# Three destination nodes to a product instead of two, in the building of a graph's adjacency matrix

## The chip, the cores and the metric

One core of one Trainium2 chip. The metric is the time of the whole program on the device in microseconds (us). Of the kernel before there are three timed runs and one profiled execution.

## What is computed

A graph of N = 6250 nodes with 128 features and E = 200000 weighted edges `(src, dst)`, sorted by `dst`. Two GraphSAGE layers come first; each takes the weighted mean of the neighbours' rows, a linear map of node and mean, and a ReLU:

```python
msgs = x[dst] * w[:, None]
agg = segment_sum(msgs, src, N)
neigh = agg / maximum(segment_sum(w, src, N), 1e-12)[:, None]
h = relu(concatenate([x, neigh], axis=1) @ W.T + b)
```

The result is normalized by row, added to `x` and layer-normalized. A relational layer follows: for each edge the source's row goes through a matrix mixed from 8 bases by the edge's type (32 types) and is summed at `dst`; then bias, ReLU, residual, layer norm.

## The kernel before

**Three stages.** (1) A dense adjacency matrix A is built in HBM: A[dst, src] is the sum of the weights of the edges between the two, 6272 x 6272 in f32 (N padded to 49 blocks of 128). (2) Both SAGE layers are products with A, read back row block by row block, four column passes a layer (392 loads at line 605, products at line 1230). (3) The relational layer gathers rows of the first part's result by edge. The change touches stage 1, and stage 2 only in its last row block.

**Before the loop** every edge gets a record of three numbers: a key for its row (`dst` and `src >> 7`), `src & 127`, and its weight. VectorE makes the first two from tiles of 128 x 1664 edges (lines 1421 to 1424). To find the first edge of every window of WIN = 2 destination nodes, it counts heads of tiles below each window's first node, one pass of 1563 columns for 128 windows (line 1432, 11 passes; ScalarE does 14 of them with Sign, line 812); GpSimd gathers one row of 128 `dst` values for each of the 3136 windows in 25 indirect DMAs (line 706), and VectorE counts again in those (line 1450). Then GpSimd gathers for each window the records of the 128 edges from its first one on (line 714, one DMA for 128 windows). TensorE transposes keys, columns and weights (line 1082) and ScalarE copies them out (line 826), so that a window is a column of 128 edges.

**The loop** of stage 1 goes over 196 batches of BATCH = 16 windows, 8 batches to a block of 128 windows. A window's product is `S1.T @ S2` over its 128 edges: S1 (128 x 98) marks an edge's row key and holds the weight, S2 (128 x 128) marks `src & 127`; edges that belong to later windows match no key. The result, 98 x 128, is two whole rows of A. The work is dealt out by hand:

- VectorE (DVE) marks the keys of 11 of 16 S1 (line 1505), all 16 S2 (line 1507), and weights 3 S1 (line 1510).
- ScalarE (ACT) weights 8 S1 (line 844) and copies the products out of PSUM, 8 windows to an eviction (line 860).
- GpSimd (POOL) makes 5 S1 whole, each in one instruction (line 732).
- TensorE (PE) makes the products (line 1118; the trace has two records for each f32 product), in groups of 8.
- SyncE (SP) stores a batch of 784 KB (line 591): one packet for each of 98 partitions x 16 windows, 512 bytes long. The staging area holds three batches.

S1 and S2 hold two batches: VectorE and GpSimd may begin batch n when the products of batch n-2 are done (semaphore `windows_multiplied`). A product waits for its S1 and S2, and group g for the eviction of group g-2 (`windows_evicted`). Once a block VectorE also makes keys (1482) and copies places (1490), TensorE transposes keys and edge tiles (1082, 1093), and in the first two blocks VectorE counts for later windows (1450).

**Stage 2** begins when the last batch is stored.

## Time and profile before

| | us |
|---|---|
| runs of the kernel before | 3975.82, 3979.74, 3988.26 |
| median | 3979.74 |
| the profiled execution's own time | 3971.91 |
| its span in the trace | 3970.1 |
| stage 1's products, first and last start | 61.5 to 868.2 |

| busy in the whole span | us | share |
|---|---|---|
| TensorE matmul | 3381.4 | 85% |
| TensorE weight load | 2262.4 | 57% |
| VectorE | 2447.5 | 62% |
| ScalarE | 1350.9 | 34% |
| GpSimd | 2381.3 | 60% |

The shares are means over three stages with different limits, and say little of stage 1; the page's slices show that there all four engines are busy, and in the later stages ScalarE hardly at all. The profiled execution's own time is 0.2% under the median.

### The profile page before, as it was taken

How to read it: one execution, taken by the hardware profiler on the slowest of the kernel's cores; microseconds unless marked ns; L12 is line 12 of the kernel's file. 1: busy time of each engine (PE TensorE's matmuls, PEld its weight loads, DVE VectorE, ACT ScalarE, POOL GpSimd, SP SyncE). 2: the span in 40 equal slices, each digit the busy share in tenths (PEclk: the TensorE clock that was granted, in tenths of full speed). 3: DMA queues.
4: the chain of work that ended last, by engine and by line, in shares of the span. 5: the costliest groups of instructions: out<-in, count | busy, mean ns of one | idle time of the engine just before them, and what ended most of it. 6: DMA issues, size and time to landing. Idle time of an engine off the chain costs nothing.

```text
span 3970.1 us, 52206 instructions
## 1 busy us (share of the span) xinstructions
PE 3381.4 (85%) x16910; PEld 2262.4 (57%) x16910; DVE 2447.5 (62%) x4629; ACT 1350.9 (34%) x3439; POOL 2381.3 (60%) x2636
## 2 busy tenths in 40 slices
PE   3999999989989989999976878887888787787864
PEld 3899999875534435444433555555555555555554
DVE  7999999977767751112224666666666566656543
ACT  5999999970000000001111222222222222222210
POOL 5888888860056764454416666666666666565563
PEclk6999999999999999999997889888888888888865
DMA  6677777778789999999962222222222222222222
GB/s 186 193 204 207 205 207 209 208 226 291 250 246 257 261 255 275 288 291 275 282 213 64 65 65 63 62 70 63 73 60 65 67 68 65 66 63 63 62 66 41
DMA packets 531571, 619.56 MB, mean 156 GB/s; under 512 B 72272, under 2 KB 458438, under 8 KB 531190
## 3 DMA queue, kind: packets, MB, share of 16 engines
q1 hardware_dynamic: 477679, 527.85, 46.2%
q0 software_dynamic: 53616, 88.30, 8.8%
q8 instruction: 140, 2.29, 0.2%
q14 instruction: 136, 1.11, 0.1%
HBM read 447.09 MB, written 168.85 MB: 155 GB/s over the span
## 4 chain that ended last, share of the span: by engine, by line
PE 52%; ACT 17%; issue 10%; DMA 8%; DVE 8%; another core or an unknown queue 3%; DVEq 1%; POOL 1%; SPq 0%; POOLq 0%
PE PS L1230 19%; PE PS L1283 13%; ACT arena L844 11%; DMA arena<-adjacency 7%; PE PS L1326 6%; ACT arena L860 5%; PE PS L1309 5%; PE PS L1345 2%; PE PS L1269 2%; DVE XT L1768 2%; PE PS L1118 1%; PE PS L1318 1%; DVE H L1748 1%; DVEq L1752 1%
## 5 line engine op out<-in xcount | busy, mean ns | idle before, releaser
L796 POOL DMA_INDIRECT arena<-x_table,rec x1170 | 1166.1, 997 | 703.3 <-issue 318.0
L775 POOL DMA_INDIRECT sorted_records<-arena x398 | 466.2, 1171 | 603.0 <-PE PS L1230 537.4
L1118 PE MATMUL PS<-arena 128*98 128x128 f32 x6272 | 761.9, 279 | 46.2 <-DVE arena L1507 13.0
L1283 PE MATMUL PS<-H,X 128*128 128x512 bf16 x1470 | 524.1, 443 | 289.1 <-issue 222.2
L1118 PEld LDWEIGHTS PS<-arena 128*98 128x98 f32 x6272 | 708.7, 166 | 95.8 <-issue 50.6
L732 POOL TENSOR_SCALAR arena<-iota,H,arena 128x98 f32<-128x98 f32 x980 | 674.0, 701 | 91.9 <-PE PS L1118 89.3
L844 ACT ACTIVATE arena<-arena 128x98 f32<-128x98 f32 x1568 | 583.0, 687 | 12.7 <-DVE arena L1505 12.6
L1230 PE MATMUL PS<-arena,X 128*128 128x512 f32 (+1 forms) x1274 | 540.1, 575 | 44.3 <-DMA arena<-adjacency 43.8
L1230 PE MATMUL PS<-arena,H 128*128 128x512 f32 (+1 forms) x1274 | 529.0, 571 | 14.4 <-DMA arena<-adjacency 14.0
L860 ACT ACTIVATE arena<-PS 98x1024 f32<-98x1024 f32 x392 | 519.7, 1326 | 12.7 <-PE PS L1118 12.7
L1768 DVE TENSOR_TENSOR XT<-XT,PS 128x64 f32 x1170 | 258.7, 221 | 345.9 <-remote 77.1
L1507 DVE TENSOR_TENSOR arena<-PS,H 128x2048 f32<-128x2048 f32 x196 | 446.8, 2280 | 0.0
L1686 DVE TENSOR_TENSOR arena<-arena 128x1536 f32<-128x1536 f32 (+1 forms) x192 | 344.0, 1792 | 160.0 <-DMA arena<-adjacency 154.0
L1777 DVE TENSOR_TENSOR arena<-arena,PS 128x336 f32 x420 | 211.3, 503 | 360.3 <-remote 115.4
L1283 PEld LDWEIGHTS PS<-H,X 128*128 128x128 bf16 x1470 | 152.6, 113 | 478.5 <-issue 333.1
L1230 PEld LDWEIGHTS PS<-arena,X 128*128 128x128 f32 x1274 | 236.4, 191 | 326.8 <-issue 194.5
L1230 PEld LDWEIGHTS PS<-arena,H 128*128 128x128 f32 x1274 | 237.4, 190 | 294.4 <-issue 206.7
L1309 PEld LDWEIGHTS PS<-arena 128*128 128x128 f32 x2340 | 321.4, 210 | 60.1 <-issue 42.4
L1309 PE MATMUL PS<-arena 128*128 128x64 f32 x2340 | 323.4, 290 | 34.6 <-issue 34.5
L1283 PE MATMUL PS<-H,arena 128*128 128x512 bf16 x735 | 324.8, 442 | 3.9 <-issue 3.7
L994 ACT ACTIVATE rec<-PS 128x512 f32<-128x512 f32 x105 | 62.7, 597 | 749.1 <-PE PS L1283 640.2
L1326 PE MATMUL PS<-arena 128*128 128x336 f32 x840 | 301.7, 483 | 10.2 <-issue 10.2
(259 smaller groups left out, 3089.3 us busy)
## 6 DMA issues: line engine op xcount, KB each, us to landing
arena<-adjacency SPq DMA_DIRECT2D x294, 768.0 KB
adjacency<-arena SPq DMA_DIRECT2D x196, 784.0 KB
arena<-adjacency SPq DMA_DIRECT2D x98, 832.0 KB
arena<-x_table,rec POOLq DMA_INDIRECT x1170
XT<-sorted_source_rows SPq DMA_DIRECT2D x105, 128.0 KB
arena<-in_edge_type SPq DMA_DIRECT2D x232, 48.0 KB
arena<-in_edge_type SPq DMA_DIRECT2D x232, 32.0 KB
XT<-sorted_relations SPq DMA_DIRECT2D x420, 8.0 KB
```

The costliest lines, as they stand in the source:

```text
L732: last = nc.gpsimd.tensor_scalar(S1[:, r, :], iota[:, 0:M1], K1T[:, v:v + 1], WWT[:, v:v + 1], ALU.is_equal, ALU.mult)
L775: pool.indirect_dma_start(rec2_d, bass.IndirectOffsetOnAxis(ap=SLOT[:, t:t + 1], axis=0), R4[:, t, :], None).then_inc(s_scat, 16)
L796: pool.indirect_dma_start(G[:, n % HELD_UNITS * UNIT_TILES + i, :], None, x1_d, bass.IndirectOffsetOnAxis(ap=SRC[:, t:t + 1], axis=0)).the ...
L844: nc.scalar.activation(S1[:, r, :], S1[:, r, :], ACT.Copy, scale=WWT[:, v:v + 1]).then_inc(s_wa, 1)
L860: nc.scalar.activation(ST[0:M1, n % 3, q * GROUP * P:(q + 1) * GROUP * P], PS[0:M1, q * GROUP * P:(q + 1) * GROUP * P], ACT.Copy).then_inc ...
L1118: last = nc.tensor.matmul(bank(2 * q + j // 4, P, j % 4 * P)[0:M1, :], S1[:, r, :], S2[:, r, :], start=True, stop=True)
L1230: last = nc.tensor.matmul(bank(bank0 + c, nb * P), (X, H1)[l][:, k, :], AB[n % 4][:, off:off + nb * P], start=(k == 0), stop=(k == NBLK - 1))
L1283: last = nc.tensor.matmul(bank(2), rows_part, ST2[i % 2][:, j, :], start=(j == 0 and a == 0), stop=(j == CLASS_BLOCKS - 1 and a == 2))
L1309: last = nc.tensor.matmul(bank(UNIT_BANKS[n % RING_BANKS], BASIS, j * BASIS), G[:, half % HELD_UNITS * UNIT_TILES + j, :], C[s % 2][:, fir ...
L1326: nc.tensor.matmul(bank(UNIT_BANKS[n % RING_BANKS], WIDE_BASIS), G2[i % 2][:, c, :], C2[i % 2][:, c, :, :].rearrange("p b j -> p (b j)"), ...
L1507: nc.vector.tensor_tensor(S2[:, whole, :], bank(4, P).unsqueeze(1).to_broadcast([P, BATCH, P]), each(K2T, n).to_broadcast([P, BATCH, P]), ...
L1686: nc.vector.tensor_tensor(ACC[p % 2][:, 0:width], ACC[p % 2][:, 0:width], AB[n % 4][:, 0:width], ALU.add).then_inc(s_acc, 1)
```

## The change

A window now holds WIN = 3 destination nodes, and there are 2100 of them: 2084 regular ones, six extra ones, and ten to fill up. A product is 128 x 147 (S1 is 128 x 128, S2 128 x 147): three rows of A have 18816 = 128 x 147 numbers, so the result is laid out as runs of 147 columns, each of which lies where it belongs in the three rows; where a run starts no longer depends on 128. A batch is 12 windows (175 batches), a group 6, a block 120 windows (10 batches, 18 blocks). VectorE marks 8 S1 and 12 S2 and weights 2; ScalarE weights 6; GpSimd makes 4. A store has 128 x 12 packets of 588 bytes.

Three nodes can have more than 128 edges (with 200000 edges 96 on average). The edges past 128 of up to six such windows go to extra windows, whose rows of A are the padding rows 6252 to 6269; X and the first layer's hidden rows there are copies of the nodes' own rows (six small loads by SyncE after batch 120; six copies by ScalarE in the first layer's last chunk). Which windows are full is found inside the loop: four steps on TensorE (at the start of blocks 2, 4, 6, 8) and four on VectorE (after the second batch of the same blocks), 22 small VectorE instructions in all. With more than six such windows the kernel's general path would run after this one; the reference's inputs have one, of 132 edges. A record's keys now need divisions by 3 and 147, done by multiplying and shifting (nine VectorE instructions over 128 x 1664 instead of three); 768 KB of loads and one pass over 128 x 1664 that tested windows of two are gone.

```diff
-WIN = 2
-NWIN = NPAD // WIN
-M1 = WIN * HI
-WBLK = -(-NWIN // P)
-GROUP = 8
-BATCH = 16
-RING1 = 32
-BY_ACT = 8
-BY_POOL = 5
+WIN = 3
+GROUP = 6
+BATCH = 2 * GROUP
+NWIN = 2100
+PER_BLOCK = 10 * BATCH
+WBLK = -(-NWIN // PER_BLOCK)
+BANK_WINDOWS = GROUP // 2
+LOWS = WIN * NPAD // P
+PLACED = BANK_WINDOWS * LOWS
+RING1 = 2 * BATCH
+BY_ACT = 6
+BY_POOL = 4
 ON_DVE = BATCH - BY_POOL
-ROW_GROUPS = [range(0, 5), range(5, 11), range(11, 18), range(18, 25)]
+WHOLE_ROWS, OVER_ROWS = divmod(NPAD, LOWS)
+EXTRAS = 6
+REGULAR = -(-N // WIN)
+LAST_REGULAR = (REGULAR - 1) * WIN
+FIRST_EXTRA = REGULAR - (WBLK - 1) * PER_BLOCK
+EXTRA_ROW = REGULAR * WIN - NFULL * P
+ROW_GROUPS = [range(0, 4), range(4, 8), range(8, 13), range(13, 18)]
...
-    return min(P, NWIN - k * P)
+    return min(PER_BLOCK, NWIN - k * PER_BLOCK)
...
-        A_d = nc.dram_tensor("adjacency", [NWIN, M1, P], F32).ap()
-        A_rows = A_d.rearrange("w (d h) c -> (w d) (h c)", d=WIN)
+        A_d = nc.dram_tensor("adjacency", [NWIN, P, LOWS], F32).ap()
+        A_rows = bass.AP(A_d.tensor, 0, [[NPAD, NWIN * WIN], [1, NPAD]])
         dst_d = nc.dram_tensor("dst_float", [E], F32).ap()
-        rec_d = nc.dram_tensor("edge_records", [E, 3], F32).ap()
+        rec_d = nc.dram_tensor("edge_records", [TBLK * P * P, 3], F32).ap()
...
-        S1 = cut(3136, RING1 * M1).rearrange("p (r m) -> p r m", m=M1)
-        S2 = cut(6272, RING1 * P).rearrange("p (r c) -> p r c", c=P)
-        ST = cut(10368, 3 * BATCH * P).rearrange("p (s r) -> p s r", s=3)
+        S1 = cut(3136, RING1 * P).rearrange("p (r m) -> p r m", m=P)
+        S2 = cut(6272, RING1 * LOWS).rearrange("p (r c) -> p r c", c=LOWS)
+        ST = cut(10368, 3 * BATCH * LOWS).rearrange("p (s r) -> p s r", s=3)
...
-            sp.dma_start(bass.AP(rec_d.tensor, 0, [[3 * P, P], [3 * P * P, 12], [1, 3 * P]]), REC[:, 0:12, :]).then_inc(s_recd, 16)
-            sp.dma_start(bass.AP(rec_d.tensor, 3 * 12 * P * P, [[3 * P, TAIL], [1, 3 * P]]), REC[0:TAIL, 12, :]).then_inc(s_recd, 16)
-            sp.dma_start(bass.AP(rec_d.tensor, 3 * WHOLE * P, [[3 * P, 1], [1, 3 * HALF_TILE]]), REC[TAIL:TAIL + 1, 12, 0:3 * HALF_TILE]).then_inc(s_recd, 16)
-            sp.dma_start(NATD2i[:, 0:12, :], blocks_of(dst, P, P)).then_inc(s_nat2, 16)
-            sp.dma_start(NATD2i[0:TAIL - 1, 12, :], tiles_of(dst, P + 12 * P * P, TAIL - 1, P)).then_inc(s_nat2, 16)
-            sp.dma_start(NATD2i[TAIL - 1:TAIL, 12, 0:HALF_TILE], tiles_of(dst, WHOLE * P, 1, HALF_TILE)).then_inc(s_nat2, 16)
+            sp.dma_start(bass.AP(rec_d.tensor, 0, [[3 * P, P], [3 * P * P, TBLK], [1, 3 * P]]), REC).then_inc(s_recd, 16)
...
-                             ST[0:M1, n % 3, :].rearrange("p (w c) -> p w c", c=P)).then_inc(s_st[n % 3], 16)
+                             ST[:, n % 3, :].rearrange("p (w c) -> p w c", c=LOWS)).then_inc(s_st[n % 3], 16)
+                if n == 120:
+                    sp.wait_ge(s_extra, 1)
+                    sp.wait_ge(s_x, 32)
+                    nodes = nc.values_load_multi_w_load_instructions(
+                        extra_nodes[0:1, 0:EXTRAS], engines=(mybir.EngineType.SP,), min_val=0, max_val=LAST_REGULAR - WIN,
+                        skip_runtime_bounds_check_because="the table holds numbers kept below the last window's")[1]
+                    for j, node in enumerate(nodes):
+                        row = EXTRA_ROW + WIN * j
+                        sp.dma_start(X[row:row + WIN, NFULL, :], x[bass.ds(node, WIN), :]).then_inc(s_xe, 16)
...
+                if k == WBLK - 1:
+                    pool.wait_ge(s_extra, 1)
...
-                    last = nc.gpsimd.tensor_scalar(S1[:, r, :], iota[:, 0:M1], K1T[:, v:v + 1], WWT[:, v:v + 1], ALU.is_equal, ALU.mult)
+                    last = nc.gpsimd.tensor_scalar(S1[:, r, :], iota[:, 0:P], K1T[:, v:v + 1], WWT[:, v:v + 1], ALU.is_equal, ALU.mult)
...
-                for i in (range(0, 4), range(4, BY_ACT))[q]:
+                for i in (range(0, BY_ACT // 2), range(BY_ACT // 2, BY_ACT))[q]:
...
-                    nc.scalar.activation(ST[0:M1, n % 3, q * GROUP * P:(q + 1) * GROUP * P],
-                                         PS[0:M1, q * GROUP * P:(q + 1) * GROUP * P], ACT.Copy).then_inc(s_ev, 1)
-                    if i == 4 and k < TBLK:
+                    nc.scalar.activation(ST[:, n % 3, q * GROUP * LOWS:(q + 1) * GROUP * LOWS].rearrange("p (b c) -> p b c", b=2),
+                                         PS[:, q * 1024:(q + 1) * 1024].rearrange("p (b c) -> p b c", b=2)[:, :, 0:PLACED], ACT.Copy).then_inc(s_ev, 1)
...
+                if c == len(CHUNKS) - 1:
+                    act.wait_ge(s_extra, 1)
+                    nodes = nc.values_load_multi_w_load_instructions(
+                        extra_nodes[0:1, 0:EXTRAS], engines=(mybir.EngineType.Activation,), min_val=0, max_val=LAST_REGULAR - WIN,
+                        skip_runtime_bounds_check_because="the table holds numbers kept below the last window's")[1]
+                    act.wait_ge(s_h1T, len(CHUNKS))
+                    for j, node in enumerate(nodes):
+                        to = (REGULAR + j) * WIN
+                        nc.scalar.activation(XT[:, to:to + WIN], XT[:, bass.ds(node, WIN)], ACT.Copy).then_inc(s_hx, 1)
...
+                for k in range(WBLK - 1):
+                    left = WBLK - 1 - k
+                    last = nc.tensor.matmul(bank(5, left, 193 + k), ones[here, :], FULL[here, k:k + 1].to_broadcast([PER_BLOCK, left]),
+                                            start=False, stop=(left == 1))
+                last.then_inc(s_order, 1)
...
+            extras = {2: next_rows, 4: full_ordered, 6: extras_picked, 8: extras_moved}
...
+                if k in extras:
+                    pe.wait_ge(s_ntc, copies_to(k))
+                    pe.wait_ge(s_loc, k)
+                    extras[k]()
...
-                        last = nc.tensor.matmul(bank(2 * q + j // 4, P, j % 4 * P)[0:M1, :], S1[:, r, :], S2[:, r, :], start=True, stop=True)
+                        last = nc.tensor.matmul(bank(2 * q + j // BANK_WINDOWS, LOWS, j % BANK_WINDOWS * LOWS), S1[:, r, :], S2[:, r, :], start=True, stop=True)
...
+            link(nc.vector.tensor_scalar(GROUP_OF, natd, 2731.0, None, ALU.mult))
+            link(nc.vector.tensor_scalar(GROUP_OF, GROUP_OF, 13, None, ALU.logical_shift_right))
+            link(nc.vector.scalar_tensor_tensor(IN_GROUP, GROUP_OF, -float(WIN), natd, ALU.mult, ALU.add))
+            link(nc.vector.scalar_tensor_tensor(FIRST_AT, IN_GROUP, float(OVER_ROWS), nats, ALU.mult, ALU.add))
+            link(nc.vector.tensor_scalar(QUOTIENT, FIRST_AT, 7134.0, None, ALU.mult))
+            link(nc.vector.tensor_scalar(QUOTIENT, QUOTIENT, 20, None, ALU.logical_shift_right))
+            nc.vector.scalar_tensor_tensor(rec_at[1], QUOTIENT, -float(LOWS), FIRST_AT, ALU.mult, ALU.add).then_inc(s_rec, 1)
+            link(nc.vector.scalar_tensor_tensor(rec_at[0], GROUP_OF, float(P), QUOTIENT, ALU.mult, ALU.add))
+            nc.vector.scalar_tensor_tensor(rec_at[0], IN_GROUP, float(WHOLE_ROWS), rec_at[0], ALU.mult, ALU.add).then_inc(s_rec, 1)
...
-                link(nc.vector.scalar_tensor_tensor(junk, NATD2.bitcast(I32), -float(WIN), NATD[:, :, 0:P], ALU.add, ALU.is_lt, accum_out=bad[:, 1:2]))
...
+            extras = {2: full_marked, 4: extras_found, 6: extras_kept, 8: extras_set}
...
-                nc.vector.tensor_tensor(S1[:, part, :], bank(4, M1).unsqueeze(1).to_broadcast([P, ON_DVE, M1]),
-                                        each(K1T, n)[:, 0:ON_DVE, :].to_broadcast([P, ON_DVE, M1]), ALU.is_equal).then_inc(s_hot, 1)
-                nc.vector.tensor_tensor(S2[:, whole, :], bank(4, P).unsqueeze(1).to_broadcast([P, BATCH, P]),
-                                        each(K2T, n).to_broadcast([P, BATCH, P]), ALU.is_equal).then_inc(s_s2, 1)
+                nc.vector.tensor_tensor(S1[:, part, :], bank(4, P).unsqueeze(1).to_broadcast([P, ON_DVE, P]),
+                                        each(K1T, n)[:, 0:ON_DVE, :].to_broadcast([P, ON_DVE, P]), ALU.is_equal).then_inc(s_hot, 1)
+                nc.vector.tensor_tensor(S2[:, whole, :], bank(4, LOWS).unsqueeze(1).to_broadcast([P, BATCH, LOWS]),
+                                        each(K2T, n).to_broadcast([P, BATCH, LOWS]), ALU.is_equal).then_inc(s_s2, 1)
                 dve.wait_ge(s_hot, n + 1)
                 nc.vector.tensor_tensor(S1[:, rest, :], S1[:, rest, :],
-                                        each(WWT, n)[:, BY_ACT:ON_DVE, :].to_broadcast([P, ON_DVE - BY_ACT, M1]), ALU.mult).then_inc(s_s1, 1)
+                                        each(WWT, n)[:, BY_ACT:ON_DVE, :].to_broadcast([P, ON_DVE - BY_ACT, P]), ALU.mult).then_inc(s_s1, 1)
...
-                    batch(k * P // BATCH + j)
+                    batch(k * PER_BLOCK // BATCH + j)
+                    if j == 1 and k in extras:
+                        extras[k]()
```

How the order moves. **VectorE in the loop of stage 1**, the end of one batch, and a whole one behind it; before (names: `windows_multiplied` is the products of batch n-2 done, `stationary_marked` its own marking of S1):

```order
L1505 TENSOR_TENSOR arena<-PS,H 128x1078 [waits windows_multiplied]
L1507 TENSOR_TENSOR arena<-PS,H 128x2048
L1510 TENSOR_TENSOR arena<-arena 128x294 [waits stationary_marked]
L1482 TENSOR_SCALAR arena<-arena,vwin 128x128 [waits window_gathered2,keys_transposed]
L1505 TENSOR_TENSOR arena<-PS,H 128x1078 [waits windows_multiplied]
```

and changed, after the second batch of block 4:

```order
L1638 TENSOR_TENSOR arena<-PS,H 128x1024 [waits windows_multiplied]
L1640 TENSOR_TENSOR arena<-PS,H 128x1764
L1643 TENSOR_TENSOR arena<-arena 128x256 [waits stationary_marked]
L1599 SCALAR_TENSOR_TENSOR arena<-PS,arena 128x18 [waits full_windows_ordered]
L1600 TENSOR_SCALAR arena,bad<-arena 128x18 [waits dve_chain]
L1601 TENSOR_TENSOR bad<-bad 128x1 [waits dve_chain]
L1602 TENSOR_SCALAR arena<-cnt 128x18 [waits dve_chain]
L1603 COPY arena<-vwin 128x18 [waits dve_chain]
L1604 TENSOR_SCALAR arena<-vwin 128x18 [waits dve_chain]
```

The three instructions of a batch are the same with fewer elements, and a new wait on TensorE stands between two batches.

**TensorE at the start of block 4**, changed (before, the products followed the transposes at once):

```order
L1128 MATMUL PS<-ident,arena 128x128 [waits keys_copied,keys_made]
L1128 MATMUL PS<-ident,arena 128x128 x2
L1152 MATMUL PS<-arena 128x18 [waits full_windows_marked,places_made,tiles_copied]
L1155 MATMUL PS<-arena,ones 128x17
L1155 MATMUL PS<-arena,ones 128x16
L1155 MATMUL PS<-arena,ones 128x15
```

Behind these stand 14 more of line 1155, each one column narrower, and then the block's first product.

**VectorE before the loop**, from the records to the counting; before:

```order
L1421 TENSOR_SCALAR arena<-XT 128x1664 [waits tiles_converted,sources_loaded]
L1422 SCALAR_TENSOR_TENSOR H<-arena 128x1664 [waits dve_chain]
L1424 SCALAR_TENSOR_TENSOR H<-arena,XT 128x1664
L1426 CAST ident_h<-ident 128x128
L1432 TENSOR_SCALAR arena,cnt<-arena,vwin 128x1563 [waits heads_copied,dve_chain]
L1432 TENSOR_SCALAR arena,cnt<-arena,vwin 128x1563 [waits dve_chain] x4
```

and changed:

```order
L1511 TENSOR_SCALAR arena<-arena 128x1664 [waits tiles_converted,sources_loaded]
L1512 TENSOR_SCALAR arena<-arena 128x1664 [waits dve_chain]
L1513 SCALAR_TENSOR_TENSOR arena<-arena 128x1664 [waits dve_chain]
L1514 SCALAR_TENSOR_TENSOR arena<-arena,XT 128x1664 [waits dve_chain]
L1515 TENSOR_SCALAR arena<-arena 128x1664 [waits dve_chain]
L1516 TENSOR_SCALAR arena<-arena 128x1664 [waits dve_chain]
L1517 SCALAR_TENSOR_TENSOR H<-arena 128x1664 [waits dve_chain]
L1518 SCALAR_TENSOR_TENSOR H<-arena 128x1664
L1519 SCALAR_TENSOR_TENSOR H<-arena,H 128x1664 [waits dve_chain]
L1520 CAST ident_h<-ident 128x128
L1526 TENSOR_SCALAR arena,cnt<-arena,vwin 128x1563 [waits heads_copied,dve_chain]
L1526 TENSOR_SCALAR arena,cnt<-arena,vwin 128x1563 [waits dve_chain] x3
```

Six more passes stand ahead of the first count, which itself is a pass shorter.

## Rows read from the trace of the kernel before

**Rows 1.** Busy time, granted clock (PEclk), DMA share and GB/s in two stretches

```profile
core 0: us, PE busy (x) PEld busy (x) DVE busy (x) ACT busy (x) POOL busy (x), PEclk, DMA share, GB/s
125.00:150.00 25.00, 22.08 (x176) 20.99 (x175) 23.20 (x35) 21.75 (x57) 18.41 (x27) 0.93 0.61 178
155.00:405.00 250.00, 241.13 (x2024) 225.67 (x2023) 239.76 (x204) 250.00 (x659) 220.78 (x318) 1.00 0.71 206
```

**Rows 2.** Timeline (start, length, merged), TensorE, where the loop starts and ends

```profile
74.11 7.34 PE L1118 MATMUL PS<-arena 128*98 128x128 f32 x42 [7.96 <-POOL arena L732]
...
859.80 8.82 PE L1118 MATMUL PS<-arena 128*98 128x128 f32 x71
```

**Rows 3.** Timeline, ScalarE, two groups of eight windows

```profile
402.71 1.54 ACT L844 ACTIVATE arena<-arena 128x98 f32<-128x98 f32 x4
403.78 1.38 ACT L860 ACTIVATE arena<-PS 98x1024 f32<-98x1024 f32 x1
404.68 0.80 ACT L826 ACTIVATE H<-PS 128x128 f32<-128x128 f32 x2
...
405.15 1.55 ACT L844 ACTIVATE arena<-arena 128x98 f32<-128x98 f32 x4
```

**Rows 4.** Timeline, VectorE, one batch of the loop

```profile
402.80 0.45 DVE L1510 TENSOR_TENSOR arena<-arena 128x294 f32<-128x294 f32 x1
403.29 1.28 DVE L1505 TENSOR_TENSOR arena<-PS,H 128x1078 f32<-128x1078 f32 x1
404.48 2.28 DVE L1507 TENSOR_TENSOR arena<-PS,H 128x2048 f32<-128x2048 f32 x1
406.68 0.45 DVE L1510 TENSOR_TENSOR arena<-arena 128x294 f32<-128x294 f32 x1
```

**Rows 5.** Timeline, TensorE, one batch of the loop

```profile
403.43 3.77 PE L1118 MATMUL PS<-arena 128*98 128x128 f32 x32
```

**Rows 6.** Timeline, TensorE, f32 products with 128 stationary columns in stage 3

```profile
3006.24 1.95 PE L1345 MATMUL PS<-XT,Wr 128*128 128x128 f32 x16
3008.02 1.30 PE L1326 MATMUL PS<-arena 128*128 128x336 f32 x4
```

**Rows 7.** Timeline, GpSimd, in the loop

```profile
403.35 3.42 POOL L732 TENSOR_SCALAR arena<-iota,H,arena 128x98 f32<-128x98 f32 x5 [0.45 <-PE PS L1118]
406.93 1.11 POOL L714 DMA_INDIRECT arena<-edge_records,idx  x1 [0.16 <-issue]
```

**Rows 8.** DMA queues (packets, MB, share of 16 engines): 400 to 800 us, then 1 to 6 us

```profile
q1 hardware_dynamic: 157251, 79.80, 68.5%
...
q1 hardware_dynamic: 2204, 1.12, 88.1%
```

**Rows 9.** Timeline, VectorE, before the loop

```profile
10.04 1.02 DVE L1421 TENSOR_SCALAR arena<-XT 128x1664 int32<-128x1664 int32 x1
11.10 2.43 DVE L1422 SCALAR_TENSOR_TENSOR H<-arena 128x1664 f32<-128x1664 f32 x1
...
17.80 1.84 DVE L1432 TENSOR_SCALAR_CACHE_REDUCE arena<-arena,vwin 128x1563 f32<-128x1563 f32 x1
...
38.48 0.34 DVE L1450 TENSOR_SCALAR_CACHE_REDUCE arena<-arena,vwin 128x128 f32<-128x128 f32 x1
...
40.58 1.88 DVE L1460 SCALAR_TENSOR_TENSOR arena<-arena 128x1664 f32<-128x1664 f32 x1
...
44.43 0.18 DVE L1462 TENSOR_TENSOR arena<-arena 128x13 f32<-128x13 f32 x1
```

**Rows 10.** Timeline, GpSimd, before the loop

```profile
46.76 0.94 POOL L714 DMA_INDIRECT arena<-edge_records,idx  x1 [0.30 <-issue]
...
52.45 0.94 POOL L706 DMA_INDIRECT H<-dst_float,idx  x1 [2.26 <-DVE idx L1443]
53.69 0.94 POOL L706 DMA_INDIRECT H<-dst_float,idx  x1 [0.31 <-issue]
...
70.60 6.86 POOL L732 TENSOR_SCALAR arena<-iota,H,arena 128x98 f32<-128x98 f32 x10
```

148 lines of the change are left out of this document (111 added, 37 removed).

## The prediction, made before the changed kernel ran

> **What bounds the kernel now.** I read the page's slices first, then a table of busy time by stretch, then the timelines of the four engines over one batch. The slices show three stages; only in the first, up to about 870 us, are all engines busy at once. Stage 1 is what the change rewrites, and its end sets when stage 2 may start, so the question is its period for each batch.
>
> The table [rows 1] shows ScalarE busy 250.00 us of 250, TensorE 241.13, VectorE 239.76, GpSimd 220.78, the DMA engines 0.71. Busy time of ScalarE overlaps itself, so I take starts instead. On ScalarE [rows 3] four weightings take 403.78 - 402.71 = 1.07 us and the eviction 404.68 - 403.78 = 0.90; a batch is two such groups: 3.94 us, without a gap. Once a block come three copies of keys (405.15 - 404.68 = 0.47 us, the third copy left out of the rows) and up to three of tiles. That makes 3.94 + 0.06 + 0.03 to 0.06 = 4.03 to 4.06 us. VectorE [rows 4] goes round in 406.68 - 402.80 = 3.88 us, with its keys and places about 3.95. TensorE [rows 5] needs 3.77 us for 32 records. The measured period: from 74.11 to 859.80 + 8.82 = 868.62 us [rows 2] TensorE made all but 22 of its 6272 records, 195.3 batches in 794.5 us, or **4.07 us a batch**. So ScalarE is the bound by a hair, VectorE is 3% behind it, TensorE 7%, GpSimd (five in 3.42 us, then 0.45 idle [rows 7]) 15%. A change that relieves one of them alone would give nothing; this one takes work from all of them at once.
>
> **The change, part by part.** The products fall from 3136 to 2100, the batches from 196 to 175. A batch costs, engine by engine:
>
> *VectorE.* From 1078 to 2048 elements the step grows from 404.48 - 403.29 = 1.19 to 406.68 - 404.48 = 2.20 us [rows 4]: 1.04 ns an element. Marking S1 falls to 1024 elements, 1.19 - 0.06 = 1.13 us; marking S2 to 1764, 2.20 - 0.30 = 1.90; weighting from 294 to 256, 0.49 - 0.04 = 0.45. Sum 3.49, with keys and places (about 0.5 us a block of ten) **3.54 us**.
>
> *ScalarE.* 1024 elements take 0.90 us, 128 take 0.47 / 3 = 0.157 [rows 3]: 0.83 ns an element. Evicting 882 costs 0.78; a weighting goes from 0.268 to 0.268 + 30 x 0.00083 = 0.292. A batch: 6 x 0.292 + 2 x 0.78 = 3.32, with copies 3.41 us.
>
> *TensorE.* 3.77 / 32 = 118 ns a record at 98 stationary and 128 moving columns [rows 5]. Could 128 stationary columns be dearer? In stage 3 sixteen such records with 128 columns each take 3008.02 - 3006.24 = 1.78 us, 111 ns [rows 6], so no. For the 147 columns I take the whole 118 ns in proportion: 136 ns, 24 x 0.136 = 3.25 us.
>
> *GpSimd.* Four instructions of 128 elements for five of 98. The row gives one size only, 3.42 / 5 = 0.684 us [rows 7]. Bounds: nothing by element, 4 x 0.684 = 2.74 us; all by element, 4 x 0.893 = 3.57. VectorE's and ScalarE's rows, the nearest, have both a fixed part and one by element, so I take the middle, 3.16, plus 1.11 / 10 for the gather: 3.27 us.
>
> *The stores.* The bytes stay (157 MB in all), but must go in three quarters of the time, in packets of 588 bytes that start anywhere instead of 512 bytes at multiples of 512. Between 400 and 800 us 157251 packets, nearly all of 512 bytes, held 68.5% of 16 engines: 27.9 ns each. In the full rush of 1 to 6 us, 2204 packets of 512 or 516 bytes held 88.1%: 32.0 ns [rows 8]. No row has an unaligned write of 588 bytes. Bounds: the packet alone counts, 27.9 ns; it costs two packets, 55.8. By bytes from 27.9 it is 32.0, the value nearest to both rows, and I take it: 1536 x 32.0 / 16 = 3.07 us, with gathers (0.71 less 0.685 of a period [rows 1, 8], 0.1 us) 3.17. Hidden, at a DMA share near 0.9 of a 3.54 us period.
>
> The longest is VectorE's 3.54 us, ScalarE 4% behind it. For 174.3 batches that is 617 us.
>
> *Once in the loop.* Counting for later windows stays with VectorE, two times five passes of 0.34 us and a link [rows 9] and two small ones: 2 x 2.35 = 4.7 us. The 22 small instructions for the extras form a chain at about 0.22 us (a row of 0.18 [rows 9] and its link), 4.8 us on the bounding engine. TensorE makes 18 small products ahead of block 4's first batch, two records each, at most 111 ns [rows 6]: 4.0 us, and as many for block 6. VectorE, queued behind its wait for them, has two batches made by then, and TensorE's slack is 0.3 us a batch; I charge 3 us. SyncE reads six numbers and issues six loads between two stores; no row shows such a read. Its nearest is GpSimd's indirect issue, 53.69 - 52.45 = 1.24 us [rows 10]: seven of those, 8.7 us, against nothing. Three staged batches cover 10.6 us less a landing, so nothing is charged; 3 us if the cover fails. Coupling between engines: before, 4.07 against 4.04; another 3 us. Sum: 617 + 4.7 + 4.8 + 3 + 3 = **632.5 us**.
>
> *Before the loop.* The records: four passes at 11.10 - 10.04 = 1.06, two contiguous ones at 1.88, three strided at 2.3 [rows 9]: 14.9 us for 5.6, so **9.3 us later**. Counting: each pass 1.88 us; the first group has four instead of five, the second four instead of six, together 5.6 us back. GpSimd's row gathers of those groups fall from 11 to 8, 3.7 us [rows 10]. The record gathers thus start where they did, near 46.5 us. Behind them GpSimd issues 10 row gathers instead of 14 before it may make its first S1: 4 x 1.25 = 5 us, about 1 us more since one S1 less is made before the first products need it. The loop's steady part starts at 67.9 instead of 74.1 us.
>
> *Elsewhere.* ScalarE's six tiny copies in the first layer's last chunk, and its reads, lie beside several row blocks of products: at most a few us, 1 charged. Stage 2 reads the same rows in the same packets.
>
> The end of stage 1 moves from 868.6 to 67.9 + 632.5 = 700.4 us: **168 us**, less 1. The sum is against the profiled execution's own 3971.9, which is 0.2% under the median of 3979.7: 3805 against the one, **3812** against the other.
>
> **Rivals.**
> 1. *GpSimd bounds.* All of its time by element: 3.57 + 0.11 = 3.68 us, 0.14 more than VectorE: 174 x 0.14 = 25 us, 3837. For it: an unusually long 0.684 us for 98 elements. Against: it must be nearly all by element. Chance 0.08.
> 2. *The stores bound, yet the kernel is faster.* From (3.54 - 0.1) x 16 / 1536 = 36 ns a packet the stores set the period; half-way between the bounds, 41.9 ns, it is 4.02 + 0.1 = 4.12 us, 174 x 0.58 = 101 us more: 3913. For it: the packet starts at no boundary at either end, and the share is near full. Against: packets of 516 bytes do not stand out [rows 8]. Chance 0.19. The Trainium skill (DMA: Bandwidth & Descriptors, "How a descriptor splits into AXI transactions") speaks against the change here: 576 bytes take 18 beats from a 256-byte boundary and 25 off one. By it a 588-byte packet would be an estimated 25 beats for the 16 of 512 bytes, 43.6 ns, and the time some 3930 us.
> 3. *The stores make it slower.* The same mechanism past break-even. The loop may last 868.6 - 67.9 - 15.5 = 785 us, 4.50 us a batch, or 4.40 x 16 / 1536 = 46 ns a packet. At the upper bound of 55.8 ns it is 5.36 + 0.1 = 5.46 us: 174 x 0.96 = 167 us over, 4147. ScalarE would wait for the staging area, TensorE for ScalarE. For it: the first and last bytes of a run share their smallest unit in HBM with neighbours that other packets write. Against: it needs 1.65 times the measured packet. Chance 0.06.
> 4. *It doesn't do what it says*, or TensorE's clock falls. If more than six windows were full, the general path would run; the inputs have one. The clock was 0.93 at 125 to 150 us and 1.00 afterwards [rows 1], where TensorE was busy 96%; it will be busy 3.25 / 3.54 = 92%. At half the clock a batch takes 6 us on TensorE; a tenth of the loop so costs 43 us, 3855. Chance 0.03.
>
> **How the numbers follow.** The forecast has 0.64, its own range 3785 to 3835: 3 us each for the reads, the small products and the coupling, up to 1% of the loop, and 7 us for the spread of the runs. Rivals 1 and 4 lie inside 3860. The upper end goes to 3920, where rival 2's middle still lies; that leaves out half of rival 2, all of rival 3 and a little below. 0.3%, some 12 us, is about what a measurement of this kernel tells from no change. Faster: 0.64 + 0.08, 0.17 of rival 2 and 0.02 of rival 4, together 0.91; within 0.3% the rest of those two, 0.03; slower rival 3, 0.06.
>
> **What would show it.** Right: VectorE's S1 marks start 3.5 to 3.6 us apart, its busy share in the loop is above 97%, ScalarE is at 95 to 100%, the last product ends near 700 us, the DMA share is 0.85 to 0.92 and the store packets take 30 to 34 ns; GpSimd has gaps. Wrong: GpSimd without gaps and the product waiting for line 732's successor (rival 1); a DMA share near 1.0 and evictions that wait for the adjacency store (rivals 2 and 3); a granted clock under 1.00 in the loop (rival 4). Stages 2 and 3 should keep their lengths within 5 us; a difference there of more would be a step that I do not have.

## The result, and the profile after the change

The changed kernel takes 4041.52 us (median of 10 runs, 4028.17 to 4054.09), the kernel before on the same chip 3980.73 (10 runs, 3954.37 to 3999.02): 1.0158 times as long, 95% interval 1.013 to 1.0185. The forecast was 3812 us, 168 us less than before; measured are 61 us more. The profiled execution took 4044.99 us, its span is 4043.2.

Of the span before, 3970.1 us, and this one, the difference is 73.1 us. It lies mostly in stage 1. TensorE's products, as the timeline has them from the loop's start to its end:

```profile
64.99 4.02 PE L1199 MATMUL PS<-arena 128*128 128x147 f32 x16 [5.95 <-DVE arena L1640]
73.94 9.68 PE L1199 MATMUL PS<-arena 128*128 128x147 f32 x56 [4.94 <-POOL arena L769]
...
917.46 3.35 PE L1199 MATMUL PS<-arena 128*128 128x147 f32 x24 [1.37 <-ACT arena L897]
940.97 4.64 PE L1319 MATMUL PS<-arena,X 128*128 128x512 f32 x6 [20.17 <-DMA arena<-adjacency]
```

The steady part runs from 73.94 to 917.46 + 3.35 = 920.81 us, where it ran from 74.11 to 868.62 [rows 2]. All but 16 of its 4200 records lie in it, 174.3 batches in 846.9 us, **4.86 us a batch**. The forecast was 3.54 us, and 632.5 us for the whole with its single charges.

The table of busy time by stretch shows which engine fills that period (columns: stretch, length, then busy time of PE, PEld, DVE, ACT and POOL, the granted clock, the DMA share, GB/s):

```profile
155.00:405.00 250.00, 188.91 (x1330) 178.64 (x1330) 180.07 (x182) 179.91 (x435) 164.21 (x209) 0.96 1.09 190
405.00:655.00 250.00, 184.48 (x1265) 174.48 (x1265) 180.60 (x172) 181.54 (x437) 166.26 (x212) 0.96 1.06 191
```

None does. VectorE, 239.76 of 250 us before [rows 1], has 180; ScalarE falls from 250.00 to 180. Only the DMA share is up, from 0.71 to 1.09 and 1.06 (packets of one engine overlap, so it can pass 1). Yet the bytes moved fall from 206 to 190 GB/s. The queue of the stores, from 155 to 655 us (packets, MB, share of 16 engines), and the store itself (KB each, median us to landing):

```profile
q1 hardware_dynamic: 159228, 92.67, 105.5%
...
adjacency<-arena SPq DMA_DIRECT2D x102, 882.0 KB, 12.0
```

A packet holds a DMA engine for 1.055 x 16 x 500 us / 159228 = **53.0 ns**, where it held it for 27.9 [rows 8]. That is a mean of very unequal packets: in the trace the median store packet took 32 ns, and the fifth of them that took over 60 ns held 47% of the time. A store lands 12.0 us after its issue; the staging area holds three batches, 14.6 us at this pace, so the next eviction into it comes late. The waits of the same stretch (us in total, times, longest):

```profile
POOL arena L769 <- PE PS L1199: 169.1, 95, 4.7
PEld PS L1199 <- issue: 139.1, 90, 2.7
DVE arena L1638 <- PE PS L1199: 138.9, 91, 4.0
ACT arena L897 <- DMA adjacency<-arena: 132.2, 97, 2.5
PE PS L1199 <- ACT arena L897: 125.5, 91, 2.5
```

Before, no eviction waits for a store in this stretch, and TensorE waits 8.3 us for evictions. These waits form one chain: the eviction (ACT, line 897) waits for the store, the products for the eviction, VectorE and GpSimd for the products of two batches ago. In the timeline of one batch each link has its place:

```profile
400.54 1.22 DVE L1638 TENSOR_TENSOR arena<-PS,H 128x1024 f32<-128x1024 f32 x1 [1.65 <-PE PS L1199]
400.60 3.11 POOL L769 TENSOR_SCALAR arena<-iota,H,arena 128x128 f32<-128x128 f32 x4 [2.00 <-PE PS L1199]
400.73 0.91 ACT L897 ACTIVATE arena<-PS 128x882 f32<-128x882 f32 x1 [1.19 <-DMA adjacency<-arena]
401.68 1.99 DVE L1640 TENSOR_TENSOR arena<-PS,H 128x1764 f32<-128x1764 f32 x1
401.78 3.35 PE L1199 MATMUL PS<-arena 128*128 128x147 f32 x24 [1.28 <-ACT arena L897]
402.41 0.89 ACT L897 ACTIVATE arena<-PS 128x882 f32<-128x882 f32 x1
403.58 0.41 DVE L1643 TENSOR_TENSOR arena<-arena 128x256 f32<-128x256 f32 x1
405.23 1.23 DVE L1638 TENSOR_TENSOR arena<-PS,H 128x1024 f32<-128x1024 f32 x1 [1.24 <-PE PS L1199]
405.65 0.91 ACT L897 ACTIVATE arena<-PS 128x882 f32<-128x882 f32 x1 [1.48 <-DMA adjacency<-arena]
```

VectorE's marks take what was forecast: 401.68 - 400.54 = 1.14 us for S1 (1.13) and 403.58 - 401.68 = 1.90 for S2 (1.90). Then it stands for 1.24 us. So the engines did become faster, and something else took their place: the third rival, "the stores make it slower".

### The profile page after: what moved, and what is told of

It is laid out like the page before. It is cut to its first block, busy times and chain, and to the rows that moved or that the text cites. A ratio compares the mean times of both kernels' runs of the same rounds, so it can differ in the third digit from the quotient of the medians.

```text
span 4043.2 us, 47149 instructions
## 1 busy us (share of the span) xinstructions
PE 3250.8 (80%) x14895; PEld 2143.7 (53%) x14895; DVE 2300.9 (57%) x4563; ACT 1170.9 (29%) x2856; POOL 2230.1 (55%) x2348
## 3 DMA queue, kind: packets, MB, share of 16 engines
q14 instruction: 129, 1.06, 0.1%
## 4 chain that ended last, share of the span: by engine, by line
PE 50%; DMA 24%; issue 9%; DVE 7%; ACT 4%; another core or an unknown queue 3%; DVEq 1%; POOL 0%; SPq 0%; ACTq 0%; POOLq 0%
PE PS L1319 19%; DMA adjacency<-arena 17%; PE PS L1372 13%; DMA arena<-adjacency 7%; PE PS L1415 6%; PE PS L1398 5%; ACT arena L897 2%; PE PS L1434 2%; DVE XT L1903 2%; PE PS L1358 2%; DVE H L1883 1%; ACT arena L881 1%; PE PS L1407 1%; DVEq L1887 1%
## 5 line engine op out<-in xcount | busy, mean ns | idle before, releaser
L812 POOL DMA_INDIRECT sorted_records<-arena x398 | 458.3, 1151 | 628.3 <-PE PS L1319 569.2
L1199 PE MATMUL PS<-arena 128*128 128x147 f32 x4200 | 616.3, 305 | 230.3 <-ACT arena L897 216.9
L1199 PEld LDWEIGHTS PS<-arena 128*128 128x128 f32 x4200 | 581.4, 199 | 264.5 <-issue 237.7
L769 POOL TENSOR_SCALAR arena<-iota,H,arena 128x128 f32<-128x128 f32 x700 | 547.2, 795 | 278.3 <-PE PS L1199 277.7
L897 ACT ACTIVATE arena<-PS 128x882 f32<-128x882 f32 x350 | 314.5, 899 | 239.8 <-DMA adjacency<-arena 223.7
L1398 PEld LDWEIGHTS PS<-arena 128*128 128x128 f32 x2340 | 322.2, 211 | 59.6 <-issue 41.5
L1640 DVE TENSOR_TENSOR arena<-PS,H 128x1764 f32<-128x1764 f32 x175 | 347.1, 1984 | 0.0
L1638 DVE TENSOR_TENSOR arena<-PS,H 128x1024 f32<-128x1024 f32 x175 | 214.1, 1223 | 233.6 <-PE PS L1199 233.5
L881 ACT ACTIVATE arena<-arena 128x128 f32<-128x128 f32 x1050 | 341.9, 394 | 8.8 <-DVE arena L1638 8.7
```

What stands on the lines that cost most here:

```text
L769: last = nc.gpsimd.tensor_scalar(S1[:, r, :], iota[:, 0:P], K1T[:, v:v + 1], WWT[:, v:v + 1], ALU.is_equal, ALU.mult)
L812: pool.indirect_dma_start(rec2_d, bass.IndirectOffsetOnAxis(ap=SLOT[:, t:t + 1], axis=0), R4[:, t, :], None).then_inc(s_scat, 16)
L881: nc.scalar.activation(S1[:, r, :], S1[:, r, :], ACT.Copy, scale=WWT[:, v:v + 1]).then_inc(s_wa, 1)
L897: nc.scalar.activation(ST[:, n % 3, q * GROUP * LOWS:(q + 1) * GROUP * LOWS].rearrange("p (b c) -> p b c", b=2), PS[:, q * 1024:(q + 1) * ...
L1199: last = nc.tensor.matmul(bank(2 * q + j // BANK_WINDOWS, LOWS, j % BANK_WINDOWS * LOWS), S1[:, r, :], S2[:, r, :], start=True, stop=True)
L1398: last = nc.tensor.matmul(bank(UNIT_BANKS[n % RING_BANKS], BASIS, j * BASIS), G[:, half % HELD_UNITS * UNIT_TILES + j, :], C[s % 2][:, fir ...
```

## The experiments

**The theories.** Rival 3 named a mechanism: the ends of a 588-byte run share a smallest unit in HBM with neighbours. Other readings of the 53.0 ns are the length alone, the start in SBUF, any start off a boundary of 64, 256 or 512 bytes, and a full queue. The experiments change where stores go while the engines' work stays.

Except for the candidates, each changed program ran once, so a difference of some 15 us between two of them says little; the period of the loop and the mean time of some 200000 packets say more. All but the candidates and the run with the start in SBUF write most of A to a tensor of its own, whose pitch, width and start can be chosen; only the first four batches go to A, and stage 2 reads the first 128 rows again and again. Its loads keep their number and size. The edit, here on the kernel before:

```diff
-        A_rows = A_d.rearrange("w (d h) c -> (w d) (h c)", d=WIN)
+        A_rows = bass.AP(A_d.tensor, 0, [[NPAD, P], [1, NPAD]])
+        PITCH, WIDTH, SHIFT = 128, 128, 3
+        B_all = nc.dram_tensor("adjacency_apart", [NWIN * M1 * PITCH + P], F32).ap()
+        B_d = bass.AP(B_all.tensor, SHIFT, [[M1 * PITCH, NWIN], [PITCH, M1], [1, WIDTH]])
...
+                if n < 4:
...
+                else:
+                    sp.dma_start(B_d[n * BATCH:(n + 1) * BATCH].rearrange("w q c -> q w c"),
+                                 ST[0:M1, n % 3, :].rearrange("p (w c) -> p w c", c=P)[:, :, 0:WIDTH]).then_inc(s_st[n % 3], 16)
```

The other edits of this kind are given by their three numbers (in f32, so SHIFT = 3 is 12 bytes).

**The kernel before, its packets moved by 12 bytes in HBM** (PITCH, WIDTH, SHIFT = 128, 128, 3):

> The kernel before, its stores of 512-byte packets shifted by 12 bytes in HBM (from the fifth batch on they go to a tensor of their own; stage 2 reads the first 128 rows again and again, so A's other rows are left out of the result). Theory A, the cost lies in packets whose ends fall inside a unit of HBM that is written whole: packets rise from 27.9 ns to 45 or more, the loop's period from 4.07 us to 4.5 or more (1568 packets x 45 / 16 = 4.4), and ScalarE's evictions wait for the store. Theory B, the cost is in the packet's size or in the rate of bytes: 28 ns and 4.07 us as before.

4068.65 us against 3919.92 on the same chip: 149 us slower, with nothing else changed, at the old size of 512 bytes. The queue of the stores, 155 to 655 us:

```profile
q1 hardware_dynamic: 165498, 83.99, 90.1%
```

That is 43.6 ns a packet instead of 27.9, and the eviction waits for the store in this run too, 58.1 us in 73 waits. The loop takes 942.9 us, from its first product to its last, instead of 807.1.

A share of 90% looks like room, but the stores of this kernel do not use all 16 DMA engines. In the trace a store of 98 partitions raises its semaphore once 0.48 us after its issue and then 14 times as its packets land; a store of 128 partitions (the changed kernel) raises it 16 times as they land. I read this as one increment for each engine that takes part, so 98 partitions go over 14 engines, 7 to each, and 14 of 16 are 88%. A batch is then 7 x 16 = 112 packets to an engine, 112 x 43.6 ns = 4.88 us for a period of 4.81. In the changed kernel it is 96 x 53.0 = 5.09 us for 4.89, packets of one engine overlapping a little.

**The kernel before, its stores read from 12 bytes further on in SBUF** (`ST = cut(10371, ...)` for `cut(10368, ...)`, A as it was):

> The kernel before, with the staging area in SBUF moved by 12 bytes, HBM addresses unchanged. Theory A: nothing changes, 28 ns and 4.07 us. Theory C, the cost is in reading unaligned runs from SBUF: packets of 40 ns or more and a period over 4.07 us.

3920.4 us, +0.5. The queue:

```profile
q1 hardware_dynamic: 196051, 99.50, 70.5%
```

28.8 ns. The start in SBUF costs next to nothing; the place in HBM is what counts.

**The changed kernel with 588-byte packets at a pitch of 640 bytes** (160, 147, 0):

> The changed kernel, its 588-byte packets written at a pitch of 640 bytes, so that each starts aligned and no two share a unit (own tensor from the fifth batch on, stage 2 reads the first 128 rows again and again, the rest of A is left out). Theory A in the form that sharing a unit with a neighbour costs: mean packet 33 ns or less, period 3.55 to 3.65 us, total near 3815. Theory A in the form that any partly written unit costs: still one such end of two, 40 to 45 ns, 4.0 to 4.3 us. Theories B and C: 53 ns and 4.85 us as in the changed kernel.

3745.05 us, 175 faster than before on its chip. The size is the same 588 bytes, only each run starts at a multiple of 128. The table by stretch:

```profile
405.00:655.00 250.00, 243.81 (x1771) 229.99 (x1770) 247.29 (x229) 247.43 (x609) 236.37 (x297) 1.00 0.91 267
```

VectorE and ScalarE are busy 99% of the time. The stores' queue, 155 to 655 us:

```profile
q1 hardware_dynamic: 219953, 128.00, 86.7%
```

31.5 ns a packet, against 32.0 in the forecast. The steady part runs from 73.73 to 693.61 us, 3.56 us a batch. This is the kernel that the forecast described.

**The changed kernel with 576 bytes of each run, whole units** (144, 144, 0; three of 147 columns aren't stored):

> The changed kernel, storing 144 of 147 columns at a pitch of 144, 576-byte packets that start and end at multiples of 64 bytes and lie side by side (three columns of each run are left out; stage 2 reads the first 128 rows again and again). Theory A: 30 to 33 ns, the loop at its engines' pace of 3.55 to 3.65 us, total near 3815. Theory B, size or rate of bytes: close to 52 ns and 4.75 us. Theory C, the source runs still start at multiples of 588 bytes in SBUF: as B.

3748.63 us, -171: 29.7 ns a packet. Beside the 31.5 ns at pitch 640, the odd 12 bytes at the end of a 588-byte run are worth 1.8 ns at most.

**The changed kernel at a pitch of 640 bytes, moved by 12** (160, 147, 3). No two packets touch the same unit here:

> As the run with 588-byte packets at a pitch of 640 bytes, with every packet's start moved by 12 bytes: both ends now fall inside a unit of 64 bytes, but no two packets share such a unit (parts of A are left out as there). If sharing a unit with a neighbour's packet is the cost (A1): 32 ns and 3.6 us as without the shift. If an unaligned start is the cost (A2): 45 ns or more, over 4.2 us.

3985.01 us against 3917.97, +67, and 240 above its twin without the shift. The queue:

```profile
q1 hardware_dynamic: 155953, 90.76, 109.4%
```

56.1 ns, even a little more than in the changed kernel. So the cost doesn't need the *sharing* of a unit, of which rival 3 spoke: partly written units cost though nobody else writes to them. Here too it is a mean: the median packet took 35 ns, 24% took over 60 ns and held 52% of the time; without the shift that was 31 ns, 0.6% and 2%.

**Shifts of the kernel before by 16, 32 and 64 bytes** (SHIFT = 4, 8, 16):

> The kernel before with its packets moved by 16 bytes (parts of A left out). A unit of 32 bytes: as with 12 bytes, 43 ns and 4.7 us. A unit of 16 bytes or less: as with 32, no cost.

> The kernel before with its 512-byte packets moved by 32 bytes in HBM (parts of A left out as in the run with 12 bytes). A unit of 32 bytes: no cost, 28 ns and 4.0 us a batch. A unit of 64 bytes or more: as with 12 bytes, 43 ns and 4.8 us.

> The same moved by 64 bytes. A unit of 64 bytes or less: no cost, 28 ns and 4.0 us. A unit of 128 bytes or more, or an effect of the 512-byte boundary itself: 40 ns or more.

16 bytes: 4097.76 against 3945.99, +152, 44.3 ns. 32 bytes: 3932.70 against 3917.97, +15. 64 bytes: 3922.32, +4. The last two have the same packets of 31.5 ns and loops of 809.1 and 807.0 us, where it was 807.1 before. The queue of the run with 64:

```profile
q1 hardware_dynamic: 196123, 99.53, 77.2%
```

So the step lies between 16 and 32 bytes: **the unit is 32 bytes**. At either of the two the packets lie across a 512-byte boundary, which costs 3.6 ns and hides here. (To start off such a boundary isn't enough: the next run's packets do, without crossing one, and take 27.9 ns.)

**The kernel before, 500 bytes of each run, starting 12 bytes into a unit and ending on its edge** (128, 125, 3):

> The kernel before, packets moved by 12 bytes as in the earlier run, but only 125 of 128 columns stored (parts of A left out): 500-byte packets that start 12 bytes into a unit and end at its boundary. Theory A2, an unaligned start costs: 43 ns and about 4.7 us a batch, as with whole packets moved by 12 bytes. Theory A3, what costs is the number of partly written units, of which only some 650 a us get through (3136 per 4.70 us with the 12-byte shift, 3072 per 4.77 with the shifted pitch of 640, 3072 per 4.85 in the changed kernel), whichever end they are at: now 1568 a batch, 390 a us at 4.03 us, below the limit, so 28 to 32 ns and 4.03 us.

3950.17 us against 3945.99, the loop 807.1 us. The queue:

```profile
q1 hardware_dynamic: 195920, 97.10, 68.3%
```

27.9 ns: no cost at all. One partial unit at the start of this packet is free, as one at its end was in the run with pitch 640. Every dear packet so far has a partial unit at **both** ends. That an unaligned start always costs (A2 in the expectations) falls. But this run changed two things: its packets also end on a 512-byte boundary, while all the dear ones lie across one. That an unaligned start costs where the packet goes on across such a boundary, whatever its end, is left as a rival. What stays is either a limit on partial units in a given time (3136 in 4.81 us in the first run, 652 per us) or a price of the packet with two of them.

**Half of the packets with two partial units, half with one** (pitch 640; every second window moved by 12 bytes, in two stores a batch):

```diff
+                    for h in range(2):
+                        sp.dma_start(bass.AP(B_all.tensor, (n * BATCH + h) * P * PITCH + 3 * h, [[PITCH, P], [2 * P * PITCH, BATCH // 2], [1, WIDTH]]),
+                                     ST[:, n % 3, :].rearrange("p (v w c) -> p v w c", w=2, c=LOWS)[:, :, h, :]).then_inc(s_st[n % 3], 16)
```

> The changed kernel with 588-byte packets at a pitch of 640 bytes, every second window of a batch moved by 12 bytes (two stores a batch, parts of A left out). Half the packets have one partly written unit of 32 bytes, half have two: 2304 a batch. Theory A3, some 640 partly written units a us get through: 2304 / 640 = 3.60 us, at the engines' pace of 3.6, so a period of 3.6 to 3.7 us, hardly an eviction that waits. Theory A4, a packet that has both ends partial costs about 55 ns whatever else is written: the mean of 55 and 32 is 43.5 ns, 1536 x 43.5 / 16 = 4.2 us.

3814.64 us against 3918.53. The loop takes 694.9 us, 3.97 a batch, between both figures. The packets decide; the queue:

```profile
q1 hardware_dynamic: 199567, 114.95, 107.2%
```

43.0 ns in the mean, and the mean of 31.5 (one partial unit) and 56.1 (two) is 43.8. So two partial ends fit as a price that each such packet pays in the mean. A batch of 1536 at 43.0 ns and a share of 1.07 takes 1536 x 43.0 / 16 / 1.07 = 3.86 us, with gathers 3.96. A limit on units speaks against this: 2304 in 3.97 us are 580 per us, where the first run had 652 and the one moved by 12 bytes at pitch 640 had 3072 in 4.98, 617. The changed kernel is further off still. Its runs start at multiples of 588 bytes, so one start and one end in eight fall on an edge; that leaves 2688 partial units in 4.89 us, 550 per us. (Where an expectation counts 3072 for it, that is too many.) By the packet's price it would be three quarters at 56.1 and one at 31.5, 50.0 ns, and it has 53.0. So the price per packet with two partial ends fits within 3 ns. The rival left above fits better: if an unaligned start is enough in a packet that crosses a 512-byte boundary, as all of 588 bytes do, seven eighths cost 56.1 and one eighth 31.5, which is 53.0 ns. No run has packets that cross such a boundary with the start alone unaligned, so the two readings stay open, and with them whether neighbours in the same unit add anything. In both a start at a multiple of 32 bytes avoids the price.

**A candidate: runs of 160 columns.** 40 runs to a row of A, rows 6400 wide, a product of 120 x 160, packets of 640 bytes at multiples of 128. The whole of A is written and read. The core of the edit:

```diff
-LOWS = WIN * NPAD // P
+LOWS = 160
+RUNS = NPAD // LOWS + 1
+HIGHS = WIN * RUNS
+PITCH = RUNS * LOWS
...
-        A_d = nc.dram_tensor("adjacency", [NWIN, P, LOWS], F32).ap()
-        A_rows = bass.AP(A_d.tensor, 0, [[NPAD, NWIN * WIN], [1, NPAD]])
+        A_d = nc.dram_tensor("adjacency", [NWIN, HIGHS, LOWS], F32).ap()
+        A_rows = bass.AP(A_d.tensor, 0, [[PITCH, NWIN * WIN], [1, PITCH]])
```

> The changed kernel with runs of 160 columns instead of 147: 40 runs to a row of A, whose pitch in HBM is 6400 numbers, so 120 x 160 to a product and packets of 640 bytes that all start at multiples of 128 bytes. Theory A: packets of 33 to 36 ns, 1440 x 35 / 16 = 3.15 us a batch, hidden; VectorE marks 960 and 1920 elements and weights 240, which makes 3.12 thousand for 3.04 thousand, 3.62 us; the loop 3.63 to 3.75 us a batch, the whole 150 to 170 us faster than before. Theory B (rate of bytes): the bytes rise by 2%, so it is as slow as the changed kernel or slower.

> The kernel with runs of 160 columns, on the same chip as the one with 152. As measured: 0.952 to 0.958 of the kernel before.

3744.86 us against 3917.97, ratio 0.9549 (0.9523 to 0.9575), and on another chip 3747.88 against 3918.53, 0.956 (0.9526 to 0.9594). It beats both kernels. Busy time in its loop:

```profile
405.00:655.00 250.00, 247.17 (x1735) 235.66 (x1734) 248.47 (x224) 248.62 (x599) 221.02 (x290) 1.00 0.95 267
```

TensorE, VectorE and ScalarE are all busy 99% of the time. The stores' queue:

```profile
q1 hardware_dynamic: 202555, 128.30, 91.3%
```

That is 36.1 ns a packet. In 500 us one eviction waited for its store, for 1.3 us (1.2 on the other chip). A store of 120 partitions goes over 15 DMA engines by its increments, 96 packets to each: 96 x 36.1 ns = 3.47 us, under the period of 3.65.

**Runs of 152 columns**, packets of 608 bytes at multiples of 32 (the same edit with LOWS = 152; 42 runs, 126 x 152):

> As the kernel with runs of 160 columns, with 152: 42 runs to a row, products of 126 x 152, packets of 608 bytes at multiples of 32 bytes that are not multiples of 64. A unit of 32 bytes: no cost of alignment, VectorE 3.08 thousand elements for 3.12, TensorE 5% less, the whole 0 to 8 us faster than with 160. A unit of 64 bytes: half of the ends are partial, 1512 a batch or 430 a us, under the limit of A3 and so hidden, but over it by A2: 4.0 us a batch or more.

> The kernel with runs of 152 columns once more, beside the one with 160. If its 38 us behind 160 columns were the chip's: within 8 us of it. If units of 64 bytes written by halves cost something: 30 to 50 us slower again, evictions waiting for the adjacency store.

3807.72 us (ratio 0.9644, 0.9617 to 0.967) and 3780.02 (0.9648, 0.9617 to 0.968). On the chip that ran both it is 32 us behind 160 columns, all in the loop: 673.5 us against 640.1. Its engines have less to do, but the waits from 155 to 655 us show the store's chain again (repeat run):

```profile
PE PS L1201 <- ACT arena L899: 31.3, 76, 0.8
PEld PS L1201 <- DVE arena L1641: 16.7, 32, 2.1
ACT arena L899 <- DMA adjacency<-arena: 26.9, 83, 0.8
```

And the queue:

```profile
q1 hardware_dynamic: 200053, 120.51, 89.7%
```

A packet costs 35.9 ns, as much as one of 640 bytes, and there are 1512 to a batch instead of 1440. What weighs more is how they are spread: a store of 126 partitions raises its semaphore 14 times as it lands, so it goes over 14 engines where 120 partitions go over 15. That makes 108 packets to an engine instead of 96, 108 x 35.9 ns = 3.88 us, and the period is 3.85. So the 32 us that the second expectation forecast came, but not by its reason: neither price nor place of a packet differs much, the number to an engine does. A run that changes the number of partitions alone was not made.

**160 columns, all of A moved by 32 bytes**:

```diff
-        A_d = nc.dram_tensor("adjacency", [NWIN, HIGHS, LOWS], F32).ap()
+        A_all = nc.dram_tensor("adjacency", [NWIN * HIGHS * LOWS + 64], F32).ap()
+        A_d = bass.AP(A_all.tensor, 8, [[HIGHS * LOWS, NWIN], [LOWS, HIGHS], [1, LOWS]])
```

> The kernel with runs of 160 columns, the whole of A moved by 32 bytes, reads too: every 640-byte packet starts and ends half-way into 64 bytes, 2880 such ends a batch, none partial by 32 bytes. If halves of 64 bytes cost at this pace: packets over 38 ns and a period of 3.8 us or more, as with 152 columns. If not: 36 ns and 3.65 us, and the 152 columns' loss is something else.

3772.23 us, one run, 24 above 160 columns on the same chip. The queue has 96.4% for 199191 packets, 38.7 ns instead of 36.1, and the loop takes 648.9 us, 9 more. So a shift by 32 bytes costs these packets 2.6 ns, and 96 x 38.7 ns = 3.72 us is the period of 3.71: the stores have just become the limit, with 8 evictions waiting 3.9 us in all. The expectation's two branches are both missed, the price over 38 ns but the period under 3.8 us. Whether a shift by 64 would cost the same, as it did at 512 bytes, wasn't run. Of the 13 us behind the loop 11 lie in stage 3, which reads no A, so they say nothing about reads of moved rows.

Taken together (loop: first product to last; "partial ends" counts the ends of a packet that lie inside a 32-byte unit; DMA engines by the increments of a store's semaphore):

| run | bytes, start | partial ends | ns a packet | DMA engines | loop, us | a batch, us |
|---|---|---|---|---|---|---|
| before | 512, 512 k | 0 | 27.9 | 14 | 807.1 | 4.12 |
| before, SBUF + 12 B | 512, 512 k | 0 | 28.8 | 14 | 809.6 | 4.13 |
| before + 64 B | 512, 512 k + 64 | 0 | 31.5 | 14 | 807.0 | 4.12 |
| before + 32 B | 512, 512 k + 32 | 0 | 31.5 | 14 | 809.1 | 4.13 |
| before + 12 B, 500 B | 500, 512 k + 12 | 1 | 27.9 | 14 | 807.1 | 4.12 |
| before + 12 B | 512, 512 k + 12 | 2 | 43.6 | 14 | 942.9 | 4.81 |
| before + 16 B | 512, 512 k + 16 | 2 | 44.3 | 14 | 944.4 | 4.82 |
| after, pitch 640 | 588, 128 k | 1 | 31.5 | 16 | 628.9 | 3.59 |
| after, 576 B | 576, 64 k | 0 | 29.7 | 16 | 628.3 | 3.59 |
| after, half + 12 B | 588 | 1 and 2 | 43.0 | 16 | 694.9 | 3.97 |
| after, pitch 640 + 12 B | 588, 128 k + 12 | 2 | 56.1 | 16 | 871.0 | 4.98 |
| after | 588, 588 k | 2 in 3 of 4 | 53.0 | 16 | 855.8 | 4.89 |
| 160 columns | 640, 128 k | 0 | 36.1 | 15 | 639.4 | 3.65 |
| 160 columns + 32 B | 640, 128 k + 32 | 0 | 38.7 | 15 | 648.9 | 3.71 |
| 152 columns | 608, 32 k | 0 | 35.9 | 14 | 673.4 | 3.85 |

## Why the prediction was wrong

**VectorE, ScalarE, TensorE.** Right. In the run with aligned packets the period was 3.56 us, where the forecast had 3.54 without its single charges and 632.5 / 174.3 = 3.63 with them, and that run was 175 us faster where 168 were forecast. (It stores most of A apart; done to the kernel before, with a shift by 64 bytes, that cost 4 us.) An eviction was to cost 0.78 us; in the ScalarE timeline the work after it starts 0.80 later. TensorE takes 3.35 us for 24 records and not 3.25. The granted clock is 1.00 again once the stores are out of the way; in the changed kernel it was 0.96, with TensorE idle a quarter of the time.

**GpSimd.** Right, by the middle of two bounds far apart: four instructions take 3.11 us, 0.778 each, where 3.16 was taken; with 98 elements one took 0.684 [rows 7]. An element costs 3.1 ns, a fixed part the rest. Rival 1 falls.

**The stores.** This is the step that failed, the price of a store packet: "By bytes from 27.9 it is 32.0, the value nearest to both rows, and I take it". In the kernel it is 53.0 ns, near the upper bound of 55.8 that stood beside it. I leaned on two rows, and neither held the case. The packets of 27.9 ns all began on a boundary of 512 bytes. Against rival 2 I argued that "packets of 516 bytes do not stand out"; but those were loads, and no run here moved the start of a load's packets in HBM by less than 32 bytes. In the stores with one partial end nothing stands out either. The estimate itself was good for an aligned 588-byte packet: 31.5 ns. The length was costed, the place was not: of the 25.1 ns that the change added to a packet, 21.5 came with the place. The other 3.6 came with the length, or with lying across a 512-byte boundary, which cost 512-byte packets as much; so that 31.5 met the 32.0 worked out by bytes may be luck. So rival 2's and rival 3's common term was the right one and was priced too low; that this term could decide was in the prediction.

**Rival 3** came in, with its price: 4.50 us a batch and 46 ns were its break-even, 4.86 and 53.0 it was. Its reason was half right. Partial units cost; that neighbours share them isn't needed for it, as the run with pitch 640 moved by 12 bytes showed. It had 0.06, because "it needs 1.65 times the measured packet". It was 1.9 times, in a resource that stood near 0.9 in the forecast. With aligned packets the DMA share is 0.87 to 0.91, so little more than the 36 ns that rival 2 named as its threshold had to show.

**Rival 2 and the skill.** By the Trainium skill (DMA: Bandwidth & Descriptors, "How a descriptor splits into AXI transactions") a packet off a 256-byte boundary was an estimated 43.6 ns. The 25 beats are the page's row for a start 224 bytes past the boundary; over the starts that multiples of 588 take its rule gives 19 to 27, 22.75 in the mean, an estimated 39.7 ns. And 43.6 ns through the prediction's own sum are 3942 us, not some 3930. The trace agrees in direction alone, and the page words the rule for what is read, while here the written side was moved. By that rule a 500-byte packet that starts 12 bytes into its boundary fetches the same 16 beats as the aligned one, and it costs the same 27.9. But packets moved by 12 and by 64 bytes should be nearly alike, and they took 43.6 and 31.5 ns. The same page's specifications ask for 512 bytes and more, "below this, SDMA does read-modify-write". The packets here are 588 bytes long, and those with two partial units are slower than aligned ones of 512: the length is no safeguard. Nor is a little under 512 dear by itself: the packets of 500 bytes took 27.9 ns.

**Before the loop** 6 us were forecast as a gain and none came: the steady part starts at 73.94 instead of 67.9 us. The timeline of GpSimd before the loop:

```profile
51.53 0.94 POOL L751 DMA_INDIRECT arena<-edge_records,idx  x1 [0.30 <-issue]
57.46 0.94 POOL L741 DMA_INDIRECT H<-dst_float,idx  x1 [4.99 <-DVE idx L1537]
...
69.76 0.94 POOL L741 DMA_INDIRECT arena<-dst_float,idx  x1 [0.30 <-issue]
70.75 6.24 POOL L769 TENSOR_SCALAR arena<-iota,H,arena 128x128 f32<-128x128 f32 x8
```

and of VectorE:

```profile
56.19 0.30 DVE L1573 TENSOR_SCALAR arena<-arena,vwin 128x128 f32<-128x128 f32 x1 [4.13 <-DMA arena<-edge_records,idx]
56.41 0.17 DVE L1534 TENSOR_SCALAR cnt<-cnt 128x5 f32<-128x5 f32 x1
```

The ten row gathers are there, four fewer as counted. But they begin at 57.46 and not at 52.45 [rows 10], because their indices come from VectorE, and VectorE waits 4.13 us for a record gather before it makes them. The record gathers began 1.6 us later than forecast, at 48.13, and the first took 1.85 us instead of 0.94. I had counted GpSimd's queue and left out whom it waits for.

**Once in the loop.** The charges were too high by a little: 632.5 us forecast, 693.61 - 73.73 = 619.9 measured with aligned packets. So of the two errors, 6 us before the loop and 13 in it, the first took half of the second away: that the aligned run came within 7 us of the forecast is in part luck.

**Elsewhere.** From the loop's end to the first product of stage 2 the changed kernel takes 20.2 us (940.97 - 920.81), before 13.0 (881.57 was that product's start): the last stores land later, +7. From there to stage 3 it is 1211.8 us against 1203.8, and stage 3 1890.4 against 1884.7, +8 and +6. Those rest on one profile each, of kernels whose runs spread over 26 and 45 us, and do not come back elsewhere: on the chip of the first four experiments stage 2 took 1173.7 and 1177.3 us in the runs of the kernel before and 1174.2 and 1178.7 in those of the changed one, stage 3 1855.5 to 1870.0 in either. The loop's 52.2 us is what the experiments explain; 52.2 + 7.2 + 8.0 + 5.7 = 73.1.

## What to carry to other kernels

A tiling that makes stores shorter or longer changes where each run starts and ends in HBM: work out both ends of a run modulo 32 bytes before costing it by its length, and pad the row's pitch until they are 0. In these runs an aligned start alone was enough. With it, 2% more bytes (160 columns instead of 147, rows of 6400) turned a loss of 1.6% into a gain of 4.5%. The number of partitions in a store counts too: here 128 went over 16 DMA engines, 120 over 15, 98 and 126 over 14, so cost the packets of one engine and not the mean share of all 16. Where a forecast puts a resource near 0.9, the price of that resource's unit deserves the first experiment: a shift of the old kernel's stores, with nothing else changed, was enough here, and a timeline shows on whom a queue waits where a count of its instructions doesn't.

## What the runs showed that was not expected

- A write to HBM with a partly written 32-byte unit at both ends took 43.6 to 44.3 ns at 512 bytes and 56.1 at 588 in the mean, against 27.9 to 31.5 with one or none. One such end was free at the start of a packet that crosses no 512-byte boundary (27.9) and nearly so at the end (31.5 ns for 588 bytes; 29.7 for 576 with none).
- The mean hides that most such packets are hardly slower: moved by 12 bytes, half of the 512-byte packets took 28 ns or less, and 13% took over 60 ns and held 35% of the time.
- A store of 98 or 126 partitions went over 14 DMA engines, one of 120 over 15, one of 128 over 16. Of the 14 in the run moved by 12 bytes, 13 landed 6.5 to 8.2 us after the issue and the last after 11.3 (medians): the eviction waits for that one. Why one lags wasn't tested.
- 16 bytes off cost as much as 12 (+152 and +149 us); 32 and 64 bytes off cost 3.6 ns a packet, which the loop hid.
- A shift by 32 bytes made 640-byte packets 38.7 ns instead of 36.1. And 608-byte packets at multiples of 32 bytes cost as much (35.9) as 640-byte ones at multiples of 128.
- The share of the DMA engines is a mean over 16. Where a store uses all of them it reads 1.06 to 1.12 at the limit; where it uses 14, 0.91 to 0.95 was the limit. With half, three quarters and all of the packets at two partial ends they moved 236, 190 and 186 GB/s, against 267 with 160 columns: a share near 1 says that the engines are held, not that they move much.
